# ScalarE issues the limits' transfers itself, and rows are padded to 640 columns

**Profiler page.** One profiled execution on the slowest core, in us unless ns is written; L12 is line 12 of the kernel. 1 busy time (PEld: TensorE's weight loads), 2 busy tenths in 40 slices (PEclk: granted clock), 3 DMA queues, 4 the chain that ended last, 5 costly groups with the idle time before them and its releaser, 6 DMA issues.

```text
span 2708.2 us, 68538 instructions
## 1 busy us (share of the span) xinstructions
PE 2534.9 (94%) x26322; PEld 1909.3 (71%) x26322; DVE 2106.2 (78%) x3794; ACT 1621.3 (60%) x3134; POOL 1186.5 (44%) x2059
## 2 busy tenths in 40 slices
PE   5799999999999999999999999999999999999985
PEld 4466777777777777777777777777777777777663
DVE  3688888888888888888888888888888888887630
ACT  1355666665666665666666566666656666765643
POOL 3114443455543445554344555434455534444433
PEclk6899999999999999999999999999999999999987
DMA  3323343333334334333323423432342343333121
GB/s 85 73 72 76 78 102 85 78 93 93 82 83 102 77 76 103 85 82 91 94 76 86 102 75 83 99 93 74 88 102 74 83 102 86 77 93 76 41 53 32
DMA packets 111154, 223.90 MB, mean 83 GB/s; under 512 B 18832, under 2 KB 38864, under 8 KB 110800
## 3 DMA queue, kind: packets, MB, share of 16 engines
q1 hardware_dynamic: 110832, 219.53, 33.0%
HBM read 49.22 MB, written 31.23 MB: 30 GB/s over the span
## 4 chain that ended last, share of the span: by engine, by line
PE 71%; DVE 13%; ACT 6%; issue 4%; POOL 4%; SPq 1%; DMA 1%; POOLq 0%; DVEq 0%; ACTq 0%
PE ring L610 15%; PE product L630 12%; PE product L634 10%; PE scores L594 6%; PE ring L697 5%; DVE prob L877 5%; PE ring L701 5%; PE scores L595 5%; DVE most L830 4%; PE ring L672 3%; PE ring L680 3%; POOL hh L1013 2%; DVE stat L906 1%; DVE parts L917 1%; PE ring L690 1%
## 5 line engine op out<-in xcount | busy, mean ns | idle before, releaser
L739 ACT ACTIVATE prob<-ring 128x512 f32<-128x512 f32 (+3 forms) x1600 | 868.8, 590 | 415.9 <-PE ring L610 373.2
L827 DVE MAX8 top<-scores 128x8 f32<-128x626 f32 (+1 forms) x640 | 495.1, 803 | 196.2 <-PE scores L595 191.1
L830 DVE TENSOR_REDUCE most<-scores 128x1 f32<-128x626 f32 (+1 forms) x640 | 490.1, 799 | 125.3 <-PE scores L595 120.4
L630 PE MATMUL product<-prob,val 128*32 128x256 f32 (+1 forms) x7680 | 528.3, 347 | 2.9 <-DVE prob L877 2.4
L634 PE MATMUL product<-prob,ones 128*32 128x256 f32 (+1 forms) x7680 | 516.1, 340 | 0.0
L877 DVE SCALAR_TENSOR_TENSOR prob<-prob 128x1024 f32<-128x1024 f32 (+3 forms) x480 | 476.8, 1026 | 19.1 <-ACT prob L739 19.1
L1049 POOL TENSOR_TENSOR gz<-gz,h_old 128x640 f32<-128x640 f32 x32 | 49.3, 1541 | 851.4 <-ACT gz L770 851.4
L889 DVE RECIPROCAL stage<-stage 128x128 f32<-128x128 f32 (+1 forms) x320 | 290.8, 918 | 120.3 <-ACT stage L749 120.2
L634 PEld LDWEIGHTS product<-prob,ones 128*32 128x32 f32 (+1 forms) x7680 | 239.6, 110 | 110.7 <-issue 0.9
L630 PEld LDWEIGHTS product<-prob,val 128*32 128x32 f32 (+1 forms) x7680 | 195.6, 109 | 154.4 <-issue 24.1
L749 ACT COPY stage<-product 128x512 f32<-128x512 f32 (+1 forms) x192 | 97.3, 507 | 262.9 <-PE product L634 262.9
(11 more groups left out here) (140 smaller groups left out, 5025.9 us busy)
## 6 DMA issues: line engine op xcount, KB each, us to landing
stack1a<-parts SPq DMA_DIRECT2D x192, 156.5 KB, 3.7
stack1b<-parts SPq DMA_DIRECT2D x192, 156.5 KB, 3.7
stack2a<-parts SPq DMA_DIRECT2D x192, 156.5 KB, 3.7
stack2b<-parts SPq DMA_DIRECT2D x192, 156.5 KB, 3.6
spill<-hx SPq DMA_DIRECT2D x32, 640.0 KB, 5.9
hxp<-spill SPq DMA_DIRECT2D x32, 640.0 KB, 4.7
expert<-experts SPq DMA_DIRECT2D x32, 514.5 KB, 3.5
h_old<-h SPq DMA_DIRECT2D x32, 320.0 KB, 3.6
```

The costliest lines, as they stand in the source:

```text
L630: pe.matmul(product[h * DK:(h + 1) * DK, 0, 0:n_c], val[a][0:m, j, h * DK:(h + 1) * DK], weights[:, h, :], start=(j == 0), stop=False)
L739: act.activation(prob[0:m, plan.place_in(phase, b, BLOCKS, RING), heads[0]:heads[-1] + 1, 0:n_c], ring[0:m, n % BANKS, 0:len(heads) * n_c] ...
L827: dve.max(top[0:m, k, :], src).then_inc(scores_free, 1)
L830: dve.tensor_reduce(most[0:m, k:k + 1], src, AX.X, ALU.max, negate=True).then_inc(scores_free, 1)
```

**Old kernel.**

| of the profiled execution | |
|---|---|
| its own time | 2709.97 us |
| span of the core | 2708.2 us |
| TensorE matmuls busy | 2534.9 us (94%) |
| VectorE busy | 2106.2 us (78%) |
| ScalarE busy | 1621.3 us (60%) |
| GpSimd busy | 1186.5 us (44%) |
| DMA queue of the program, packets' share of 16 engines | 33.0% |
| mean granted TensorE clock | 0.973 |
| chain that ended last | PE 71%, DVE 13%, ACT 6%, issue 4%, POOL 4% |

**Computes.**

```python
h = mdct(x)                                   # (32, 626, 128)
# attention on layernorm(h), 4 heads of 32
local = merge(softmax(where(QK1 >= kth(QK1, 5), QK1, -inf)) @ V1) @ Wo1.T + bo1
glob  = merge(softmax(Q2 @ K2.T / sqrt(32)) @ V2) @ Wo2.T + bo2     # from local
h = h + layernorm(x_normed + glob) * gamma + beta
# feed-forward on layernorm(h)
x_attn = normed @ attn_w.T + attn_b + xf
y = gelu(x_attn @ fc1[e].T + b1[e]) @ fc2[e].T + b2[e]
h = h + gelu(y @ next_w.T + next_b)
```

**Modification.** ScalarE issues each of the four transfers of limits per batch itself, directly behind its copy of those limits to `limit_row`, after it has waited for the end of that copy; the sync engine no longer issues them. Apart from that, `parts` and the four stacks get rows of 640 columns in place of 626; the 12 transfers of a stack move whole rows, so 640 columns each, and GpSimd fills the new columns of `parts` with zeros once. Matmuls read the same columns as before.

```diff
-        parts = sb("parts", [P, 4, C], F32R)
+        parts = sb("parts", [P, 4, CP], F32R)
...
-        stack = [[sb(f"stack{a}{n}", [KT, 2, H, C], F32R) for n in "ab"] for a in (1, 2)]
+        stack = [[sb(f"stack{a}{n}", [KT, 2, H, CP], F32R) for n in "ab"] for a in (1, 2)]
...
-            def send_limits(it, a, half, offset):
-                done_alone(sp, it, offset, "rows" + "12"[a], half)
-                lo_c, n_c = GROUP[half]
-                sp.dma_start(
-                    stack[a][(it.parity + offset) % 2][KS:KT, 0, :, lo_c:lo_c + n_c].bitcast(F32),
-                    limit_row[:, lo_c:lo_c + n_c].unsqueeze(1).broadcast_to((2 * H, H, n_c)),
-                ).then_inc(limits_in[a][half], 16)
...
             def body(it):
                 if plan.has(it, -2):
-                    send_limits(it, 1, 1, -2)
...
-                if plan.has(it, 0):
-                    send_limits(it, 0, 0, 0)
...
-                if plan.has(it, 0):
-                    send_limits(it, 0, 1, 0)
...
-                if plan.has(it, -1):
-                    send_limits(it, 1, 0, -1)
...
                     take(act, act.copy, lambda o, i, b: act.activation(o, i, ACT.Identity, bias=b), it, name, off, part)
+                    if name in ("rows1", "rows2"):
+                        send_limits(it, int(name[-1]) - 1, off, part)
+
+            def send_limits(it, a, off, half):
+
+                alone(act, ring_free, plan.unit_number(it, off, "rows" + "12"[a], half) + 1)
+                lo_c, n_c = GROUP[half]
+                act.dma_start(
+                    stack[a][(it.parity + off) % 2][KS:KT, 0, :, lo_c:lo_c + n_c].bitcast(F32),
+                    limit_row[:, lo_c:lo_c + n_c].unsqueeze(1).broadcast_to((2 * H, H, n_c)),
+                ).then_inc(limits_in[a][half], 16)
...
+            pool.memset(parts[:, :, C:CP].bitcast(F32), 0.0).then_inc(prep_g, 1)
```

More of the change, by code:

```diff
@@ L492, in _ @@
             sp.dma_start(row[:], rows_in.unsqueeze(0).broadcast_to((P, NROW, D))).then_inc(consts_in, 16)
-            alone(sp, prep_g, 7)
+            alone(sp, prep_g, 8)
             for a in (0, 1):
                 for n in (0, 1):
-                    sp.dma_start(stack[a][n][KS:KT, 1, :, :].bitcast(F32), gT[0:2 * H, :, :]).then_inc(choice_in, 16)
+                    sp.dma_start(stack[a][n][KS:KT, 1, :, 0:C].bitcast(F32), gT[0:2 * H, :, :]).then_inc(choice_in, 16)
             def done_alone(sp, it, offset, name, part):
@@ L580, in prepare @@
                 pe.wait_ge(prep_v, 15)
-                pe.wait_ge(prep_g, 7)
+                pe.wait_ge(prep_g, 8)
             def score(it, back, phase, k):
@@ L817, in prepare @@
                 dve.tensor_tensor(bo2_row, second[:, P:2 * P], bo2_row, ALU.add).then_inc(prep_v, 1)
-                dve.wait_ge(prep_g, 7)
+                dve.wait_ge(prep_g, 8)
                 dve.tensor_copy(ident_r[:], ident[:]).then_inc(prep_v, 1)
@@ L947, in _ @@
             pool.memset(ones[:], 1.0).then_inc(prep_g, 1)
-            pool.wait_ge(prep_g, 4)
+            pool.memset(parts[:, :, C:CP].bitcast(F32), 0.0).then_inc(prep_g, 1)
+            pool.wait_ge(prep_g, 5)
             pool.affine_select(out=ident[:], in_=ident[:], compare_op=ALU.not_equal, fill=1.0, base=0,
@@ L955, in _ @@
                 if n == 0:
-                    pool.wait_ge(prep_g, 6)
+                    pool.wait_ge(prep_g, 7)
             def norm(it, off, s, step, k):
```

**Forecast.** The prediction took TensorE to bound the kernel, its matmuls busy for 94% of the span. It added 32 x 0.75 = 24 us of ScalarE delay to 2712.6 us, giving 2737 us, with a range of 2709 to 2755 us.

**Outcome.** Run time went up by 1.5%.

The changed kernel took 2751.56 us (median of four runs, 2747.72 to 2758.86) against 2712.65 us before. The ratio is 1.0146 with a 95% interval of 1.0134 to 1.0158: 38.9 us slower. The profiled execution has a span of 2751.4 us against 2708.2 us, 43.2 us more; the runs of the changed kernel scatter by 11 us, and this one lies 1.7 us above their median.

A forecast was written before the change was run, and what follows sets the result against it.

The forecast's parts named there:

- ScalarE's issue delays its next work by about 0.9 us: Behind each copy of limits: ScalarE waits for the copy's end, then the issue, 0.08 + 0.09 + 0.72 us, four times a batch.
- Ahead of the table load and the gelus the delay reaches TensorE: First part of attention 1's limits: ScalarE works without pause to an exponent TensorE awaits; 0.75 us a batch reaches TensorE.
- The other three issues fall before stretches where ScalarE idles: Three of the four issues per batch precede stretches where ScalarE idles anyway; no cost was charged for them.
- What the change removes is nearly free: Late limits made TensorE wait once in the whole span, 3.6 us; earlier transfers of limits don't shorten its long waits.
- The padding is worth a few us at most: Stacks' transfers carry 2% more bytes, matmuls' columns stay as they are; a few us either way.
- The sum: Whole kernel: 32 x 0.75 = 24 us added to 2712.6 us gives 2737 us.

**Why the prediction was right in its direction and short in its size.**

The main cause of the measured 38.9 us is the time for which each issue holds ScalarE behind the two copies of attention 1's limits: a batch, from one gelu of ScalarE to the next, takes 80.27 us in place of 79.40. With those two issues back on the sync engine, and attention 2's two left on ScalarE, the kernel took 2718.63 us, 32.9 us less than 2751.56, and its batch 79.40 us. With ScalarE issuing all four, while the sync engine waited for the copies in its old places and so gave its other transfers in their old order, the kernel took 2740.93 us and its batch 80.29: 29 us of loss are left by ScalarE's issues alone. The 10.6 us between this and 2751.56 are the second, smaller cause, the freed order of the sync engine's transfers. The two add up to more than the loss, because the first kernel also restored two of the sync engine's waits.

- *ScalarE's issue delays its next work by about 0.9 us.* Right: the exponent behind the first copy starts 1.00 us later than before, and the one behind the second 0.85 us, of which the issue itself is 0.71 to 0.73 us. A kernel in which ScalarE waited for its copies without issuing took 2714.81 us, 1.0010 of before, so the wait alone costs nothing.
- *Ahead of the table load and the gelus the delay reaches TensorE, 0.75 us a batch, since a wait for ScalarE at the ring is paid in full.* The place was right, "in full" was not, and so the term was mis-sized: it cost 0.57 us. TensorE's wait for the exponent's bank grew by 1.01 us, but 0.44 us came back 5 us later, where TensorE had waited 0.63 us for the copy to `xf`. That wait was known, as a total of 11.5 us, and was not counted as a cushion; no working was given for 0.75 out of 0.9. With this one issue back on the sync engine the kernel took 2733.94 us, and its batch fell from 80.27 to 79.70 us.
- *The other three issues fall before stretches where ScalarE idles, so they are free.* This step failed for one of them. Behind the second part of attention 1's limits ScalarE did idle 0.30 us, but the exponent there empties the ring's bank that TensorE wants 0.52 us after its end; delayed by 0.85 us, it costs about 0.3 us a batch. Putting this issue back too brought the batch from 79.70 to 79.40 us. Attention 2's two issues were free, as said.
- *What the change removes is nearly free.* This step failed as well: it asked only what waits for limits, not what the sync engine does once it no longer waits for them. It read 640 KB of spilled rows 20 us earlier, right behind 514.5 KB for the expert; in the profiled execution the limits issued next came late, TensorE waited 1.60 us for them and then ran about 10 us at half its clock. That cost 7.9 us of the 10.1 by which the first gelu was late. With the sync engine's waits restored neither the late limits nor the low clock was there.
- *The padding is worth a few us at most.* Right for the padding by itself: alone it took 2713.59 us, 1.0007 of before. The kernel with ScalarE's issues and rows of 626 columns took 2741.33 us, about 10 us less than the whole change, at the same 80.26 us a batch. So the padding may make the loss outside the regular batch worse once the transfers collide; the stacks' transfers landed in 3.7 to 3.9 us with it and in 3.6 to 3.8 without (medians). But one of the four runs without it took 2750.85 us, as long as with it, and whether the padding matters there stays open.
- *The sum.* 24 us were forecast, as 0.75 us in each of 32 batches, and nothing else. The two profiled executions are 43.2 us apart: 22.6 us of regular loss (0.87 us in each of 26 batches in the middle), 10.1 us up to the first gelu, 9.1 us in irregular batches in the middle, and 1.4 us elsewhere. That 0.87 comes near 0.75 is luck: an overestimate of 0.18 us and a missed 0.30 us nearly cancel. The other 20.6 us had no term. The time lay inside the range, near its upper end, with 24 of the 38.9 us forecast.

**What to carry to other kernels.**

An issue of a transfer is work for the engine that gives it, here 0.7 us each, though the profile's busy time leaves it out; price it by the start of the instruction behind it, and follow that instruction's output to the engine that wants it, since idle time on the issuing engine is no proof that a delay is free. A wait in a queue of transfers is also what spaces them out: before taking one away, list what stands behind it and what that will collide with. Before charging a delay in full, look for the next wait on the same engine, which may give half of it back.

**What the runs showed of the hardware.**

- One transfer of 32 rows of 456 bytes or 2 KB holds the issuing engine for 0.71 us on ScalarE and 0.72 us on the sync engine; a single read of 640 KB takes the sync engine 0.33 us to issue. The Trainium skill, DMA: Bandwidth & Descriptors, section "Issuing engines are not separate DMA queues", calls the time to start a transfer usually small beside the transfer. The 640 KB read agrees, 0.33 us against 4.7 us to its landing (median, kernel before). That does not make it small for the engine: two of the four issues here cost 0.87 us a batch.
- A stall of 1.60 us in a stretch where TensorE was already less busy (3.13 and 2.34 us of two stretches of 4 us) was followed by about 10 us at 1.2 GHz. In the kernel with rows of 626 columns the stall was 1.11 us, TensorE was busy for 2.50 and 2.64 us of the same stretches, and the full clock stayed. Why it fell in the one and not in the other is not shown.
- With the stall ahead of the turned x (the product that exponent's bank is for) at 1.28 us in place of 0.27, five later batches of the changed kernel have a short stretch of reduced clock (near 465, 949, 1352, 1755 and 2480 us), and each of these batches took 81.3 to 81.5 us in place of 80.27. The kernel before had none up to 2510 us, and neither had the one with that stall undone. The two other kernels that kept the long stall had two and three of them, and the one with a stall of 0.5 us had one, near 2440 us. By the Trainium skill, TensorE: Matmul & The Clock Gate, Part 1, the gate sets the clock by how busy TensorE has been; the trace agrees as far as the order of events goes, a stall and then a low clock.
